# First attention of two gated cross-attention blocks: five pieces of side work cut up, maxima turned ahead of the key projection, one load moved

### Which function is being tuned?

```python
x = x + tanh(g_xattn[0]) * xattn0(layernorm(x), ctx, mask, mask, Wq, bq, Wk, bk, Wv, bv)   # 16 heads of 8 channels
x = x + tanh(g_ffn[0])   * bitlinear_ffn(layernorm(x), w1, b1, w2, b2)    # hidden 1024
x = x + tanh(g_xattn[1]) * chunked_causal_attention(layernorm(x), ctx, ctx)
x = x + tanh(g_ffn[1])   * moe(layernorm(x), router_w, expert_w, out_w)   # 8 experts, top 2

# xattn0: dot = q.k / sqrt(8); mask = outer(target_mask, source_mask)
#         amap = softmax(mask * dot - (1 - mask) * 1e6) * mask;  out = amap @ v
# weight of the feed-forward: s = 1 / max(mean|w|, 1e-5);  clip(round(w * s), -1, 1) / s
```

### What was edited?

- The load of x for batches 3 to 7 (640 KB) is issued after the parts of batch 1 are stored, no longer after those of batch 0.
- From the fourth turn, the maxima of batch i - 3 are turned at place 1 (before: 2) and the key projection of batch i is at place 2 (before: 1), with the waits on bank 7 that go with it.
- The two gate operations (128 x 2048 each, in one block after turn 4) become four of half the size, between the maxima of turns 4 and 5; the casts of the causal mask go from the end of turn 4 to that of turn 3.
- The sums of weight magnitudes on ScalarE (two of 2048 columns) become eight of 512, at the odd places of turns 6 and 7; the eight partial sums are added later. The two weight loads get a semaphore each.
- Each step of the weight rounding and each reciprocal is done in two halves; the halves of the first weight's rounding and of the reciprocal have a `row_max` between them.

```diff
@@ -113,7 +113,8 @@
         ob = sb("ob", [P, F])
         g_raw = sb("g_raw", [P, 4])
         tg = sb("tg", [P, 4])
-        wsum = sb("wsum", [P, 2])
+        wsum = sb("wsum", [P, 2, 4])
+        wpieces = sb("wpieces", [P, 2, 4])
         wtotal = sb("wtotal", [P, 2])
         wmean = sb("wmean", [P, 2])
         wscale = sb("wscale", [P, 2])
@@ -237,7 +238,7 @@

         FIRST = 3 * NP + 6
         LAST = NB + 3
-        K_PLACE, MAXIMA_PLACE, V_PLACE, Z_PLACE = 1, 2, 3, 5
+        K_PLACE, MAXIMA_PLACE, V_PLACE, Z_PLACE = 2, 1, 3, 5
         RECIP_AT = 12
         APART, EARLY = 2, 3

@@ -308,7 +309,7 @@

                     src = bass.AP(both.tensor, both.offset, [list(both.ap[0]), [far * F, 2], [1, first * F]])
                     sp.dma_start(dst[:, :, n0 * F:(n0 + first) * F], src).then_inc(S["stored"], 16)
-                if b == 0:
+                if b == 1:
                     load("ld_x2", (xs[:, EARLY:NB, :], x_in[EARLY:NB].rearrange("b p f -> p b f")))
                 if b == 1:
                     load("ld_ctx2", (cs[:, EARLY:NB, :], ctx_in[EARLY:NB].rearrange("b p f -> p b f")))
@@ -357,17 +358,17 @@
                 if i == 3:
                     load("ld_gate", (gate_mask[:, :, :], bcast(mask_rows, P)))
                 if i == 4:
-                    load("ld_w", (w1f[:, :, :], w1_t.rearrange("(c p) h -> p c h", p=P)))
+                    load("ld_w1", (w1f[:, :, :], w1_t.rearrange("(c p) h -> p c h", p=P)))
                 if i == 5:
-                    load("ld_w", (w2f[:, :, :], w2_t.rearrange("(c p) f -> p c f", p=P)))
+                    load("ld_w2", (w2f[:, :, :], w2_t.rearrange("(c p) f -> p c f", p=P)))
                 if i == 6:
                     load("ld_rest", (b1[:, :], bcast(b1_in, P)), (b2[:, :], bcast(b2_in, P)),
                          (rw[:, :, :], router_w.rearrange("(c p) e -> p c e", p=P)), (rb[:, :], bcast(router_b, P)),
                          (ow[:, :, :], out_w.rearrange("(c p) f -> p c f", p=P)), (ob[:, :], bcast(out_b, P)))

 
-            sp.wait_ge(S["w1_done"], 3)
-            sp.wait_ge(S["w2_done"], 3)
+            sp.wait_ge(S["w1_done"], 6)
+            sp.wait_ge(S["w2_done"], 6)
             for c in range(FC):
                 sp.dma_start(ew[c], expert_w[:, c * P:(c + 1) * P, :].rearrange("e p d -> p e d"))\
                     .then_inc(S["ld_ew"], 16)
@@ -428,8 +429,8 @@
             def attn_out(b):

                 pool.wait_ge(S["o_read"], b + 1)
-                if b == 0:
-                    pool.wait_ge(S["gate_ready"], 2)
+                if b % (NB // 2) == 0:
+                    pool.wait_ge(S["gate_ready"], 2 if b == 0 else 4)
                 pool.tensor_tensor(y_ffn[:, 0, :], ozs[:, 0:F], gate_mask[:, b, :], ALU.mult)
                 pool.tensor_tensor(attn[:, :], ozs[:, F:2 * F], gate_odd[:, b, :], ALU.mult).then_inc(S["o_gated"], 1)
                 pool.wait_ge(S["o_gated"], b + 1)
@@ -511,13 +512,13 @@

         @block.scalar
         def _(act):
-            def sum_magnitudes(w, src):
-
-                act.wait_ge(S["ld_w"], 32)
-                if w:
-                    act.wait_ge(S["w1_abs"], w)
-                act.activation(hr[:, :, :].rearrange("p a b -> p (a b)"), src[:, :, :].rearrange("p a b -> p (a b)"),
-                               ACT.Abs, accum_out=wsum[:, w:w + 1]).then_inc(S["w1_abs"], 1)
+            def sum_magnitudes(w, src, j):
+
+                act.wait_ge(S[("ld_w1", "ld_w2")[w]], 16)
+                piece = slice(512 * j, 512 * j + 512)
+                act.activation(hr[:, :, :].rearrange("p a b -> p (a b)")[:, piece],
+                               src[:, :, :].rearrange("p a b -> p (a b)")[:, piece],
+                               ACT.Abs, accum_out=wsum[:, w, j:j + 1]).then_inc(S["w_abs"], 1)

             def evac_q(b):
                 act.wait_ge(S["k_ps" if b <= APART else "q_ps"], b + 1)
@@ -571,7 +572,7 @@

             def evac_weight_sums():
                 act.wait_ge(S["wsum_ps"], 1)
-                act.activation(wtotal[:, :], PS[:, 7, F:F + 2], ACT.Copy).then_inc(S["wtotal_ready"], 1)
+                act.activation(wpieces[:, :, :].rearrange("p w j -> p (w j)"), PS[:, 7, F:F + 8], ACT.Copy).then_inc(S["wtotal_ready"], 1)

             def evac_x(b):

@@ -595,6 +596,8 @@
                         evac_oz(at[0])
                     if i < NB and u == k_place(i) + 2:
                         middle_parts(i)
+                    if i in (6, 7) and u % 2:
+                        sum_magnitudes(i - 6, (w1f, w2f)[i - 6], u // 2)
                     if i == NB and u == 1:
                         evac_weight_sums()
                     if 3 <= i < NB + 3 and u == MAXIMA_PLACE:
@@ -604,10 +607,6 @@
                 if i == 2:
                     act.wait_ge(S["ld_const"], 16 * 6)
                     act.activation(tg[:, :], g_raw[:, :], ACT.Tanh).then_inc(S["tanh_ready"], 1)
-                if i == 6:
-                    sum_magnitudes(0, w1f)
-                if i == 7:
-                    sum_magnitudes(1, w2f)

 
             def gelu(b):
@@ -770,11 +769,14 @@
                 dve.tensor_tensor(mparts[:, :, 1, :, :], m32[:, :, :, :], mparts[:, :, 0, :, :], ALU.subtract)\
                     .then_inc(S["m_parts"], 1)

-            def recip_sums(b):
-                dve.wait_ge(S["z_ps"], b + 1)
-                if b:
-                    dve.wait_ge(S["o_scaled"], b)
-                dve.reciprocal(recip_z[:, :], PS[:, 7, 0:F]).then_inc(S["z_recip"], 1)
+            def recip_sums(b, half):
+                if half == 0:
+                    dve.wait_ge(S["z_ps"], b + 1)
+                    if b:
+                        dve.wait_ge(S["o_scaled"], b)
+                ins = dve.reciprocal(recip_z[:, half * P:(half + 1) * P], PS[:, 7, half * P:(half + 1) * P])
+                if half:
+                    ins.then_inc(S["z_recip"], 1)

             def stats_x0(b):
                 dve.wait_ge(S["x0_ready"], b + 1)
@@ -782,22 +784,36 @@

             def weight_scales():
                 dve.wait_ge(S["wtotal_ready"], 1)
+                link(dve.tensor_reduce(wtotal[:, :], wpieces[:, :, :], AX.X, ALU.add))
                 link(dve.tensor_scalar(wmean[:, :], wtotal[:, :], 1.0 / (HID * F), EPS_Q, ALU.mult, ALU.max))
                 dve.tensor_scalar(mean127[:, :], wmean[:, :], 1.0 / 127.0, None, ALU.mult)
                 dve.reciprocal(wscale[:, :], wmean[:, :]).then_inc(S["wscale_done"], 1)
                 dve.wait_ge(S["wscale_done"], 1)

-            def quantise_weights(w, src, dst, done, step):
-
-                src = src[:, :, :].rearrange("p a b -> p (a b)")
+            def gate_half(half, odd):
+
+                if odd and half == 0:
+                    dve.wait_ge(S["tanh_ready"], 1)
+                    dve.wait_ge(S["ld_gate"], 16)
+                if not odd:
+                    dve.wait_ge(S["gate_ready"], 2 * half + 1)
+                g = gate_mask[:, half * NB // 2:(half + 1) * NB // 2, :]
+                out = gate_odd[:, half * NB // 2:(half + 1) * NB // 2, :] if odd else g
+                dve.tensor_scalar(out, g, tg[:, 0:1], slot_of[:, odd:odd + 1], ALU.mult, ALU.mult)\
+                    .then_inc(S["gate_ready"], 1)
+
+            def quantise_weights(w, src, dst, done, step, half):
+
+                src = src[:, :, :].rearrange("p a b -> p (a b)")[:, half * HID:(half + 1) * HID]
+                dst = dst[:, :, :].rearrange("p a b -> p (a b)")[:, half * HID:(half + 1) * HID]
                 if step:
-                    dve.wait_ge(S[done], step)
+                    dve.wait_ge(S[done], 2 * step - 1 + half)
                 if step == 0:
                     dve.tensor_scalar(src, src, wscale[:, w:w + 1], 1.0, ALU.mult, ALU.min).then_inc(S[done], 1)
                 elif step == 1:
                     dve.tensor_scalar(src, src, -1.0, ROUND, ALU.max, ALU.add).then_inc(S[done], 1)
                 else:
-                    dve.tensor_scalar(dst[:, :, :].rearrange("p a b -> p (a b)"), src, ROUND, None, ALU.subtract)\
+                    dve.tensor_scalar(dst, src, ROUND, None, ALU.subtract)\
                         .then_inc(S[done], 1)

             def scales(a, inv, w, b):
@@ -848,14 +864,17 @@
                         norm_x(i + 1)
                     if 2 <= i < NB + 2:
                         row_max(i - 2, k)
-                    if i >= 5 and k == (1 if i == LAST else RECIP_AT):
-                        recip_sums(i - 5)
+                    if i >= 5 and k - (1 if i == LAST else RECIP_AT) in (0, 1):
+                        recip_sums(i - 5, k - (1 if i == LAST else RECIP_AT))
                     if i == 8 and k == 8:
                         weight_scales()
-                    if i == 9 and k in (4, 8, 12):
-                        quantise_weights(0, w1f, w1q, "w1_done", k // 4 - 1)
+                    if i in (4, 5) and k in (3, 9):
+                        gate_half(i - 4, int(k == 3))
```

(39 more changed lines are left out.)

### What did one profiled run look like?

The page is one execution under the profiler, slowest core; times in us unless marked ns, Lnnn a source line. Parts: engine busy times, 40 slices in busy tenths (PEclk is TensorE's granted clock), DMA queues, the critical chain, the costliest instruction groups (busy, mean ns, idle before and its releaser), DMA issues.

```text
span 362.8 us, 6009 instructions
## 1 busy us (share of the span) xinstructions
PE 295.6 (81%) x2072; PEld 146.4 (40%) x2082; DVE 291.8 (80%) x598; ACT 190.6 (53%) x331; POOL 120.7 (33%) x184
## 2 busy tenths in 40 slices
PE   2459599889798898884776667889897899999994
PEld 1212234334343333331454334555556544444441
DVE  2489658987889999998999587888894587888885
ACT  3401258867888768763554266666664143333332
POOL 2570313265473556645279532222211000000000
PEclk9999659999999999997899889999999679999998
DMA  5697664747854000700000300000000000000000
GB/s 154 189 291 223 185 201 148 234 127 204 236 180 121 3 5 5 231 2 0 1 2 1 117 1 0 2 1 2 2 0 2 2 1 1 14 14 14 31 15 29
DMA packets 34950, 27.14 MB, mean 75 GB/s; under 512 B 3000, under 2 KB 34248, under 8 KB 34664
## 3 DMA queue, kind: packets, MB, share of 16 engines
q1 hardware_dynamic: 34920, 26.75, 24.2%
HBM read 19.27 MB, written 8.20 MB: 76 GB/s over the span
## 4 chain that ended last, share of the span: by engine, by line
PE 43%; DVE 30%; issue 8%; DMA 7%; SPq 6%; ACT 5%; POOL 2%; ACTq 0%; DVEq 0%; POOLq 0%
PE PS L1375 16%; DVE m L761 5%; DMA qk_rows<-parts 4%; PE PS L1165 4%; PE PS L1120 4%; DVE recip_z L777 3%; DVE m L940 3%; DVE qst L941 3%; PE PS L1149 3%; PE PS L1293 3%; SPq L268 2%; PE PS L1418 2%; PE PS L1322 2%; DVE amax L898 2%; DVE wide L892 2%
## 5 line engine op out<-in xcount | busy, mean ns | idle before, releaser
L761 DVE TENSOR_REDUCE m<-PS 128x2 f32<-128x512 f32 x128 | 80.7, 681 | 16.3 <-PE PS L1120 15.9
L548 ACT ACTIVATE wide<-PS 128x512 f32<-128x512 f32 x128 | 68.9, 597 | 26.0 <-PE PS L1149 25.2
L1120 PE MATMUL PS<-kst,qst 64*128 64x256 bf16 x256 | 50.9, 309 | 11.3 <-DVE m L761 6.0
L1165 PE MATMUL PS<-wide,vz 128*32 128x256 f32 x512 | 42.2, 402 | 1.8 <-ACT ozs L570 1.5
L713 ACT ACTIVATE hr<-hr 128x512 f32<-128x512 f32 x32 | 20.2, 630 | 41.4 <-DVE hr L1006 41.4
L1149 PE MATMUL PS<-qst,kst 64*128 64x256 bf16 x256 | 35.7, 284 | 3.5 <-DMA qst<-maxima 3.0
L1120 PEld LDWEIGHTS PS<-kst,qst 64*128 64x128 bf16 x256 | 18.3, 100 | 46.0 <-DVE m L761 25.2
L1375 PE MATMUL PS<-w1f,xt 128*128 128x512 f32 x64 | 35.5, 639 | 0.0
L1375 PE MATMUL PS<-w2f,xt 128*128 128x512 f32 x64 | 34.3, 619 | 0.0
L1006 DVE TENSOR_TENSOR hr<-PS,wide 128x512 f32<-128x512 f32 x32 | 22.1, 690 | 10.2 <-PE PS L1375 8.9
L1050 DVE SCALAR_TENSOR_TENSOR acc<-hr,gates,acc 128x256 f32<-128x256 f32 x56 | 26.9, 481 | 1.2
(11 more groups left out here) (142 smaller groups left out, 533.4 us busy)
## 6 DMA issues: line engine op xcount, KB each, us to landing
qst<-qk_rows SPq DMA_DIRECT2D x7, 512.0 KB, 4.1
kst<-qk_rows SPq DMA_DIRECT2D x7, 512.0 KB, 5.5
qk_rows<-parts SPq DMA_DIRECT2D x8, 384.0 KB, 3.0
qk_rows<-parts SPq DMA_DIRECT2D x8, 256.0 KB, 3.3
qk_rows<-parts SPq DMA_DIRECT2D x8, 128.0 KB, 4.0
gate_mask<-in_mask_rows SPq DMA_DIRECT2D x1, 1024.0 KB, 7.2
w1f<-in_w_t SPq DMA_DIRECT2D x1, 1024.0 KB, 7.8
w2f<-in_w_t SPq DMA_DIRECT2D x1, 1024.0 KB, 8.2
```

The lines of the kernel that those rows point to most:

```text
L548: act.activation(prob[:, u % 4, 2 * F * e:2 * F * (e + 1)], PS[:, RING + n % RING, :], ACT.Exp, scale=SCALE0).then_inc(S["prob_ready"], 1)
L761: dve.tensor_reduce(m32[:, :, e, pr], PS[:, n % RING, :].rearrange("p (w s) -> p w s", w=2), AX.X, ALU.max, negate=True).then_inc(S["s_max ...
L1120: mm = pe.matmul(PS[:, n % RING, tt * F:(tt + 1) * F], qst[head, z, pr, tt * P:(tt + 1) * P], kst[head, z, pr, :], start=True, stop=True)
L1165: mm = pe.matmul(PS[32 * j:32 * j + 32, 6, what * F:(what + 1) * F], w[:, c0:c0 + 32], p, start=(g == 0), stop=(g == 7), skip_group_check= ...
```

### How long did it take before?

| what | value |
|---|---|
| median of 3 runs | 369.73 us (364.87 to 370.55) |
| profiled execution | 364.58 us, span 362.8 us |
| PE busy | 295.6 us (81%) |
| DVE (VectorE) busy | 291.8 us (80%) |
| ACT (ScalarE) busy | 190.6 us (53%) |
| `row_max` (L761) | 128 of 681 ns |
| reciprocal of 128 x 256 (L777) | 8 of 1746 ns |
| 121 to 137 us: busy PE / DVE | 14.33 / 15.50 of 16 us |
| 76 to 91 us: busy PE / DVE | 13.75 / 12.68 of 15 us |

### Faster or slower?

| | before | after |
|---|---|---|
| median of 10 runs each, us | 364.4 (358.75 to 370.55) | 381.23 (378.56 to 386.68) |
| profiled execution, its span, us | 364.58, 362.8 | 379.22, 377.4 |

A forecast was written before the change was run, and what follows sets the result against it. It took VectorE's wait for x to bound the start and TensorE's waits the middle: 369.7 + 3.8 (start) - 1.8 (gates) - 1.8 (key projection, magnitudes) - 0.3 (reciprocals) = 369.6 us. Range 363.5 to 375, 8 times in 10.

The forecast's parts named there:

- Gates: Casts, gates and the wait after them, VectorE's block from 63.57 to 66.75: spread over two batches, 1.8 us saved.
- Start: First transfers: moved x load lands near 26.3, first maximum 6.6 us later, VectorE gives back 2.80, about 3.8 us stay.
- Key projection and magnitudes: Stalls on the chain, 1.29 us at 95.68 and 2.01 at 109.25: pieces and more room save some 1.8 us.
- Halves where VectorE is full: Weight rounding on VectorE: cutting it into pieces brings nothing.
- split reciprocals: Reciprocals in halves let TensorE run on, but end later: 0.3 us saved.
- The way to slower: Late first maximum costs its full 6.6 us, ScalarE's added pieces eat the savings: about 376 us; slower by over 2%: 0.15.

### Why was the prediction wrong?

The forecast was 369.6 us with 363.5 to 375, from a base of 369.7: a loss at the start and savings in the middle that cancel. Measured were 381.2 against 364.4 us, ratio 1.0535 (1.0463 to 1.0607).

**Main cause.** VectorE, which must take a batch's maxima before anything else of it can go on, waits in program order for two loads that come late: 14.36 us (before 5.55) for x of batches 3 to 7, and 6.45 us (before none) for the mask rows of the gates. When the maxima of batch 2 were complete, the kernel after was 13.2 us late (76.39 against 63.24). With the x load put back alone that point came at 67.54, and the kernel took 374.6 us, 6.6 less. With the load of the mask rows also issued ahead of the parts of batch 3, and every piece and the new order kept, it came at 63.45, and the kernel took 367.3 us, 7.3 less again. So the two waits made 12.9 of the 19.6 us by which the first hidden layer came late. The other 6.9 us (175.15 against 168.21 with both loads early) arise later, and the added instructions of the pieces are part of them.

**Gates: the step that failed.** It was forecast that spreading the gates over two batches saves 1.8 us. In the kernel after, turn 4 (batch 2's maxima) took 22.13 us against 16.37, with the wait of 6.45 us in it. The step asked only how long the block holds VectorE and not whether its input would be there. The trace of before had the answer: the mask rows were issued at 49.14, and such a load takes 7.2 us to land by the profile page's list of issues, so near 56.3, while the first piece was reached 4.3 to 4.9 us into turn 4 in the three kernels that have it, which is 51 to 52 in the times of before. In the kernel after the issue itself slipped to 57.42, behind parts that the late x had delayed. Without the wait no saving of 1.8 us is shown, nor ruled out: turns 4 and 5 took 32.4 us with the pieces and an early load, and 33.5 (turn 5 at granted 0.91) with the block in the otherwise same kernel, and the four pieces held VectorE for 5.2 us, the block for 2.7. The saving was also put too high. It took TensorE to starve during casts, block and the wait after them, 63.57 to 66.75, but in the trace of before TensorE was busy for 2.51 of these 3.18 us and then idled 0.87 us for VectorE (busy times in the order PE, PEld, DVE, ACT, POOL):

```profile
63.57:66.75 3.18, 2.51 (x26) 0.88 (x18) 3.14 (x8) 1.99 (x5) 0.00 (x0) 1.00 0.76 220
```

```profile
67.49 0.28 PE L1120 MATMUL PS<-kst,qst 64*128 64x256 bf16 x1 [0.87 <-DVE m L761]
```

**Start: right mechanism, too small.** It was forecast that the moved x load lands behind the second parts near 26.3, that the first maximum comes 6.6 us late, and that 3.8 us stay. VectorE's wait ended at 28.46 and the first maximum came 8.7 us late. The landing was set equal to that of the parts, but the load is issued at 21.12, behind them, and came in 7.3 us later. The next batch was to give 2.80 us back; its turn shortened by 1.95 (12.55 against 14.50), since VectorE still waited 1.19 and 0.59 us there for TensorE. With the load put back alone the maxima of batch 1 ended 6.8 us earlier (47.50 against 54.26), and the time fell by 6.6 us, of which 2.1 is the gates' wait, shorter by then (4.31 against 6.45). Moved alone in the kernel before, the load cost 2.2 us by medians, ratio 1.0222 (1.0072 to 1.0372), and 4.6 us at the first hidden layer by the trace, whose turn 4 was 2.1 us shorter at a higher granted clock.

**Key projection and magnitudes: forecast 1.8 us saved, no saving showed.** The key projection's wait changed its partner: it now follows the turned maxima closely and waits for ScalarE's copy of them, 4.0 us in five waits, where 2.4 us of unexplained waiting in three had been. Rows of the waits (what waits, for whom, us in total, times, longest), after:

```profile
PE PS L1100 <- ACT mrows L556: 4.0, 5, 1.2
PE PS L1092 <- DVE recip_z L777: 2.3, 2, 1.1
```

and before:

```profile
PE PS L1089 <- issue: 2.4, 3, 1.3
PE PS L1081 <- DVE recip_z L777: 1.1, 2, 0.5
```

Putting the order back, with the x load and the gates already back, changed the first hidden layer by 0.3 us and the time from 370.1 to 369.1 us, which is not resolved. The magnitudes grew on ScalarE from 2 x (1.92 + 0.21) = 4.3 us to 8 x (0.65 + 0.22) = 7.0 us, and turns 6 and 7, in which they lie, are 0.9 and 0.8 us longer than before. Turn 7 took 16.56 or 16.57 us in every kernel with the pieces and 15.74 and 15.90 in the two without, all at full granted clock. No run took the magnitudes back alone; that the 0.8 us of turn 7 are theirs rests on this comparison, and for turn 6 it is argued, not shown.

**Halves where VectorE is full: forecast as nothing, they cost.** The cost of another instruction was left out. A reciprocal of 1.75 us became two of 0.94, a rounding step of 1.23 to 1.28 two of 0.68 to 0.75, and the last step of 1.16 to 1.23 two of 0.69 to 1.22. Turn 9, where the first weight is rounded, took 15.84 us before and 17.91 at a granted clock of 0.81 after; with the x load and the gates put back it took 17.09 at full clock, and with reciprocals and rounding whole as well 15.84 again. The forecast that split reciprocals save 0.3 us by letting TensorE run on failed too: the next query projection waits for the second half, and that wait grew from 1.1 to 2.3 us in two (the rows of L1081 and L1092 above).

**The way to slower** that was named (first maximum at full cost, ScalarE's pieces eating the savings, 376 us) had the start and the pieces in the right direction, but not the wait for the mask rows.

**Left open.** With both waits gone the kernel stays slower than before: 367.3 against 364.3 us by medians, ratio 1.0236 (1.0104 to 1.0368), which is 8.6 us, and 6.9 us at the first hidden layer. The trace of that run puts 0.9 and 0.8 us of these in turns 6 and 7, 1.7 in turn 8 (16.19 us at a granted clock of 0.89, against 14.91 at 1.00 in the kernel after and 14.48 before), 2.1 in turn 9 (17.90 at 0.81, of which 1.25 are the halves by the runs at full clock) and 2.0 from there to the hidden layer, of which some 1.3 are the halves by the runs with and without them; turn 5 is 0.7 shorter. How much of the clock's share is chance isn't settled. The trace of before ran turns 3 and 4 at granted 0.71 and 0.74, so in another execution its 63.24 may come earlier and the difference to it be larger.

### What carries over to other kernels?

Before an operation is moved earlier or cut into a critical loop, look up when its inputs land, and where in the DMA queue they are issued: an engine that works in program order turns a late load of side work into idle time of its main work. A load may be moved only behind what its first waiter needs, and that waiter is found in program order, not by where the data is used for good. Where an engine is full, every cut is an added instruction (1.25 us in turn 9 here); that cutting pays where it has time to spare was the hope, and none of these runs shows it.

### What did the runs show of the hardware?

**A piece of work on VectorE can last twice as long beside GpSimd.** A 128x1024 piece of the gates took 0.80 us where GpSimd was idle. The in-place one took 1.79 where GpSimd's record starts 0.08 us after its own, and 0.86 where it starts 0.84 us before. In the kernel after:

```profile
79.44 0.80 DVE L802 TENSOR_SCALAR gate_odd<-gate_mask,tg,slot_of 128x1024 f32<-128x1024 f32 x1
...
85.42 1.79 DVE L802 TENSOR_SCALAR gate_mask<-gate_mask,tg,slot_of 128x1024 f32<-128x1024 f32 x1
```

```profile
85.50 1.16 POOL L407 TENSOR_TENSOR parts<-rest,parts 128x512 bf16<-128x512 f32 x1 [1.57 <-ACT parts L540]
86.61 1.17 POOL L417 TENSOR_TENSOR vsb<-vsb,bv 128x256 f32<-128x256 f32 x1
```

and in the turn before:

```profile
71.76 0.86 DVE L802 TENSOR_SCALAR gate_mask<-gate_mask,tg,slot_of 128x1024 f32<-128x1024 f32 x1
...
70.92 1.16 POOL L407 TENSOR_TENSOR parts<-rest,parts 128x512 bf16<-128x512 f32 x1 [7.93 <-ACT parts L540]
72.03 1.17 POOL L417 TENSOR_TENSOR vsb<-vsb,bv 128x256 f32<-128x256 f32 x1
```

VectorE's piece ends at 87.21 and at 72.62, both times 0.54 or 0.55 us after the end of GpSimd's first operation (86.66, 72.08), whenever it started. GpSimd's second, 0.72 us elsewhere, took 1.17 and ended 0.57 or 0.58 us after VectorE's piece. All six in-place pieces in the three traces that have them behave so: two of 0.86 us, four of 1.78 or 1.79. In place is not the reason: the block's two operations in the kernel before, one in place and one not, took 1.35 and 1.34 us for twice the elements, with GpSimd idle. By the Trainium skill, SBUF — State Buffer, section "SBUF: two separate sides", the port pair that VectorE, in a 2-port performance mode, and GpSimd share is an exclusive lock: whichever starts first gets it for its whole instruction, and the other fully blocks. The trace agrees that each holds the other up rather than slowing it. It does not bear out that the start on record decides: at 85.42 VectorE's record starts 0.08 us earlier, and yet it ends behind GpSimd's.

**The granted clock of TensorE differs between executions, and in turn 4 it doesn't tell all.** Turn 4 with the gates in one block after it took 16.37 us at 0.74 in the kernel before and 14.27 at 1.00 with the x load moved alone. Eight weighing matmuls on the chain took 1.01 us at 51.48 and 0.57 at 58.00 within that turn of before, in keeping with the two levels of 1.2 and 2.4 GHz: the granted clock was 0.50 up to 54.87 and 1.00 from 56.87 on. In five of the six runs that put back or move a part, turn 4 reads 1.00 throughout, and still the first one to three of its eight groups of weighing matmuls took 1.08 us, as those of before did at 0.50. In the run with reciprocals and rounding whole (turn 4: 16.77 us):

```profile
55.62 1.08 PE L1172 MATMUL PS<-wide,vz 128*32 128x256 f32 x8
57.38 0.64 PE L1172 MATMUL PS<-wide,vz 128*32 128x256 f32 x8
```

From turn 5 to the first hidden layer, groups of 1.08 us stand only in turns whose granted clock is under 1.00. So turns 5 to 9 can be compared at equal granted clock, and turn 4 can't by that number alone: its differences of up to 2.5 us at 1.00 (14.27 to 16.77) are as large as the savings that were forecast.
